# A new plan of all engines' orders in a fused Mamba mixer and gated FFN

### Which function is being tuned?

```python
def _attn(xn, W_in, conv_w, conv_b, Wx, dt_ln_w, b_ln_w, c_ln_w, Wdt, dt_bias, A, D_param, W_out):
    # H = 512, D = 1024, N = 16, K = 4, R = 32
    u, gate = jnp.split(xn @ W_in.T, 2, axis=-1)
    x = jnp.transpose(u, (0, 2, 1))
    x = jax.lax.conv_general_dilated(x, conv_w[:, None, :], window_strides=(1,), padding=[(K - 1, 0)],
                                     dimension_numbers=('NCH', 'OIH', 'NCH'), feature_group_count=D)
    u = jax.nn.silu(jnp.transpose(x, (0, 2, 1)) + conv_b)
    dt, Bm, Cm = jnp.split(u @ Wx.T, [R, R + N], axis=-1)
    dt, Bm, Cm = _rmsnorm(dt, dt_ln_w), _rmsnorm(Bm, b_ln_w), _rmsnorm(Cm, c_ln_w)
    delta = jax.nn.softplus(dt @ Wdt.T + dt_bias)

    def step(state, xs):
        d_t, B_t, C_t, u_t = xs
        state = jnp.exp(d_t[..., None] * A) * state + (d_t * u_t)[..., None] * B_t[:, None, :]
        return (state, jnp.einsum('bdn,bn->bd', state, C_t))
    _, ys = jax.lax.scan(step, init, xs)
    y = (jnp.swapaxes(ys, 0, 1) + u * D_param) * jax.nn.silu(gate)
    return y @ W_out.T

def _ffn(x, W_gate, W_up, W_down):      # fp16 weights, M = 1792
    h = jax.nn.silu(x @ W_gate.T) * (x @ W_up.T)
    return h @ W_down.T

x = hidden_states                       # (2, 1024, 512) float32
xn = _layernorm(x)
return x + _attn(xn, ...) + _ffn(xn, ...)
```

### What was edited?

New tables give every piece of side work another tick, and so every engine another order, with other PSUM banks; the work itself is the same. The head has 481 ticks instead of 513. In it the first two `Z` products come ahead of the third FFN product and of the first gate product; the statistics, the normalization and the transposes (`XT`) of the second chunk come earlier. SyncE issues the stores of `w_dn` at the tick of the last `UT` product of the first chunk, instead of at the ticks of the casts. The last gate product, before at ticks 8145 to 8148, has its four parts at 7650 to 7682.

```diff
--- before.py
+++ after.py
@@ -34,129 +34,129 @@
 
 TICK = 16
-FIRST, LAST = -513, 8406
+FIRST, LAST = -481, 8406
 
 SLOT = {
-    "DTT": (-108, 1574, 3621, 5732,),
+    "DTT": (-91, 1574, 3621, 5761,),
-    "GT": (-104, -98, -86, -73, 15, 21, 27, 34, 418, 449, 450, 451, 642, 673, 674, 675, 1217, 1218, 1219, 1220, 1313, 1314,
...
-        7681, 7682, 8145, 8146, 8147, 8148,),
+    "GT": (-46, -40, -34, -27, 47, 53, 97, 98, 385, 417, 418, 419, 611, 641, 642, 643, 1185, 1217, 1218, 1219, 1313, 1345,
...
+        7587, 7588, 7650, 7651, 7681, 7682,),
-    "LN.s": (-513, -505, -497, -489, -291, -275, -248, -220, 1465, 1497, 1593, 1625, 3513, 3609, 3673, 3705,),
+    "LN.s": (-481, -473, -465, -457, -391, -385, -379, -358, 1113, 1145, 1241, 1305, 3161, 3193, 3289, 3353,),
-    "LN.x": (-465, -460, -455, -449, -198, -189, -184, -178, 2369, 2385, 2386, 2401, 4417, 4433, 4434, 4449,),
+    "LN.x": (-433, -428, -422, -417, -271, -266, -261, -245, 1379, 1380, 1426, 1441, 3427, 3441, 3458, 3473,),
-    "SSM": (-207, -200, -194, -187, -181, -174, -168, -161, 1505, 1506, 1507, 1508, 1509, 1510, 1537, 1538, 3521, 3553, 3554,
...
+    "SSM": (-183, -177, -170, -164, -157, -151, -144, -138, 1444, 1445, 1473, 1474, 1475, 1476, 1477, 1478, 3493, 3494, 3521,
...
-    "UP": (-155, -142, -129, -61, 2, 98, 130, 132, 195, 225, 417, 481, 578, 676, 833, 1025, 1026, 1154, 1185, 1251, 1281, 1378,
...
+    "UP": (-129, -116, -59, -21, 24, 129, 130, 161, 194, 225, 355, 481, 515, 644, 801, 865, 1025, 1122, 1153, 1281, 1282, 1378,
...
-    "UT": (-418, -411, -405, -399, -393, -386, -380, -374, -368, -361, -355, -349, -343, -336, -330, -324, -318, -311, -305,
-        -299, -293, -286, -280, -274, -263, -256, -250, -244, -235, -229, -222, -216, 161, 162, 193, 194, 353, 385, 386, 387,
...
+    "UT": (-385, -379, -373, -367, -360, -354, -348, -342, -335, -329, -323, -317, -310, -304, -298, -292, -285, -279, -273,
+        -267, -260, -254, -248, -242, -235, -229, -223, -217, -210, -204, -198, -191, 162, 163, 164, 193, 321, 322, 353, 354,
...
-    "UT.1": (-381, -356, -330, -305, -279, -253, -225, -197, 249, 441, 569, 729, 1145, 1265, 1361, 1425, 2577, 2641, 2745,
...
+    "UT.1": (-349, -324, -298, -273, -248, -224, -199, -175, 249, 377, 537, 697, 1115, 1249, 1361, 1425, 2553, 2609, 2705,
...
-    "WD": (-427, -402,),
+    "WD": (-395, -370,),
-    "WP": (8001, 8002, 8003, 8004, 8005, 8006, 8081, 8082, 8083, 8084, 8085, 8086,),
+    "WP": (8001, 8002, 8003, 8004, 8005, 8006, 8097, 8098, 8099, 8100, 8101, 8102,),
-    "XT": (-442, -439, -435, -430, 97, 99, 129, 131, 2401, 2433, 2465, 2467, 4450, 4481, 4513, 4545,),
+    "XT": (-410, -406, -403, -398, -104, -87, -83, -72, 1921, 1953, 1955, 1956, 4001, 4034, 4035, 4065,),
-    "YB": (593, 641, 1090, 1153, 1697, 1699, 2145, 2146, 2627, 2689, 3169, 3234, 3650, 3682, 4193, 4194, 4705, 4707, 5249,
...
-        5313, 5698, 5700, 6241, 6242, 6753, 6785, 7362, 7409, 7746, 7777, 8263, 8266,),
+    "YB": (609, 610, 1089, 1121, 1729, 1731, 2114, 2145, 2689, 2690, 3201, 3233, 3681, 3713, 4193, 4225, 4769, 4770, 5282,
...
+        5314, 5698, 5699, 6273, 6274, 6721, 6785, 7377, 7409, 7746, 7777, 8263, 8266,),
-    "Z": (-92, -79, -67, -13, 547, 577, 1057, 1122, 1601, 1604, 2081, 2113, 2593, 2625, 3137, 3202, 3649, 3681, 4129, 4161,
...
+    "Z": (-78, -69, 18, 37, 561, 577, 1057, 1073, 1601, 1604, 2050, 2081, 2594, 2609, 3107, 3138, 3650, 3653, 4098, 4131, 4644,
...
-    "Z.e": (-83, -71, 1, 2, 545, 577, 1057, 1121, 1601, 1602, 2113, 2145, 2593, 2611, 3105, 3185, 3634, 3665, 4130, 4163, 4641,
...
+    "Z.e": (-69, -59, 17, 49, 545, 561, 1057, 1073, 1601, 1617, 2081, 2097, 2593, 2609, 3105, 3138, 3633, 3665, 4129, 4161,
...
-    "soft": (-64, 34, 609, 1154, 1649, 2161, 2641, 3201, 3681, 4194, 4673, 5281, 5793, 6227, 6754, 7393,),
+    "soft": (-52, 65, 578, 1121, 1666, 2131, 2643, 3169, 3681, 4209, 4722, 5281, 5793, 6225, 6737, 7361,),
...
 BANK_OF = {
-    "DTT": (1, 2, 2, 0,),
+    "DTT": (0, 1, 2, 1,),
-    "XT": (0, 1, 2, 0, 2, 0, 2, 2, 2, 2, 2, 2, 0, 0, 0, 0,),
+    "XT": (0, 1, 2, 0, 0, 1, 2, 1, 1, 0, 2, 0, 2, 0, 2, 0,),
-    "Z": (0, 1, 0, 2, 0, 1, 0, 0, 0, 1, 0, 0, 2, 2, 1, 1, 2, 1, 1, 1, 2, 0, 1, 1, 0, 1, 1, 1, 2, 2, 0, 0,),
+    "Z": (0, 2, 1, 1, 1, 1, 0, 2, 2, 0, 2, 0, 2, 1, 1, 1, 2, 2, 0, 0, 0, 2, 0, 0, 1, 0, 1, 1, 1, 1, 0, 1,),
@@ -437,7 +437,7 @@
                     sp.dma_start(wdn16, w_dn).then_inc(s_w16, 16)
                 if h == SLOT["DTT.e"][0]:
                     sp.dma_start(acc[:], x[0]).then_inc(s_acc, 16)
-                for i in now(h, "WD"):
+                for i in range(2 if h == SLOT["UT"][DT * HT - 1] else 0):
                     sp.wait_ge(s_wdn, i + 1)
                     rows = slice(i * WDN_M[0], i * WDN_M[0] + WDN_M[i])
                     sp.dma_start(wdn_rows[rows].rearrange("m p h -> p m h"),
```

More of the change, by code:

```diff
@@ L36 @@
 TICK = 16
-FIRST, LAST = -513, 8406
+FIRST, LAST = -481, 8406
 SLOT = {
[6 rows of a table removed]
-    "DN.a": (1009, 1010, 1905, 1906, 3225, 3226, 4065, 4066, 5393, 5394, 6209, 6210, 7313, 7314, 7961, 7962,),
-    "DTT": (-108, 1574, 3621, 5732,),
-    "DTT.e": (-102, 1570, 3617, 5731,),
[7 rows of a table removed]
[L57 to L62, removed]
-    "LN.s": (-513, -505, -497, -489, -291, -275, -248, -220, 1465, 1497, 1593, 1625, 3513, 3609, 3673, 3705,),
-    "LN.x": (-465, -460, -455, -449, -198, -189, -184, -178, 2369, 2385, 2386, 2401, 4417, 4433, 4434, 4449,),
-    "SSM": (-207, -200, -194, -187, -181, -174, -168, -161, 1505, 1506, 1507, 1508, 1509, 1510, 1537, 1538, 3521, 3553, 3554,
[L66 to L70, removed]
[6 rows of a table removed]
-    "UP.h": (-112, -110, -102, -7, 58, 129, 161, 217, 353, 385, 481, 545, 609, 673, 849, 1041, 1049, 1156, 1217, 1268, 1273,
[5 rows of a table removed]
-    "UP.t": (-140, -127, -113, -27, 33, 81, 145, 161, 225, 257, 433, 497, 593, 658, 833, 1025, 1041, 1153, 1217, 1265, 1281,
[5 rows of a table removed]
-    "UP.v": (-118, -115, -107, -15, 57, 121, 153, 185, 345, 377, 475, 537, 603, 665, 833, 1025, 1042, 1154, 1209, 1266, 1270,
[18 rows of a table removed]
-    "UT.c": (-390, -365, -339, -314, -289, -266, -235, -207, 209, 401, 529, 689, 1137, 1249, 1345, 1409, 2561, 2626, 2737,
-        2817, 2897, 3297, 3393, 3457, 4609, 4705, 4785, 4881, 4929, 5073, 5489, 5537,),
-    "UT.t": (-358, -333, -307, -277, -252, -223, -192, -173, 321, 489, 625, 769, 1185, 1282, 1379, 1442, 2610, 2674, 2769,
-        2851, 2961, 3330, 3426, 3490, 4642, 4740, 4833, 4914, 5009, 5154, 5522, 5571,),
-    "UT.u": (-351, -325, -300, -268, -242, -214, -185, -168, 354, 505, 641, 793, 1201, 1274, 1378, 1434, 2609, 2682, 2769,
-        2850, 2969, 3329, 3418, 3482, 4641, 4737, 4825, 4913, 5017, 5177, 5522, 5569,),
-    "WD": (-427, -402,),
-    "WE": (8278, 8291, 8303, 8316, 8328, 8341, 8353, 8366,),
-    "WE.a": (8289, 8314, 8339, 8364,),
[3 rows of a table removed]
-    "WO.a": (2337, 2338, 2521, 2522, 4369, 4370, 4545, 4546, 6401, 6402, 6657, 6658,),
-    "WP": (8001, 8002, 8003, 8004, 8005, 8006, 8081, 8082, 8083, 8084, 8085, 8086,),
-    "WP.a": (8065, 8066, 8187, 8191,),
-    "XH": (-418, 1571, 3761, 5905,),
-    "XH.l": (-378, -370, -362, -354, 1665, 1666, 1667, 1873, 3873, 3889, 3905, 3921, 5921, 5937, 5953, 5969,),
-    "XT": (-442, -439, -435, -430, 97, 99, 129, 131, 2401, 2433, 2465, 2467, 4450, 4481, 4513, 4545,),
-    "XT.e": (-437, -433, -429, -423, 98, 113, 129, 146, 2433, 2449, 2481, 2497, 4481, 4513, 4545, 4561,),
-    "YB": (593, 641, 1090, 1153, 1697, 1699, 2145, 2146, 2627, 2689, 3169, 3234, 3650, 3682, 4193, 4194, 4705, 4707, 5249,
-        5313, 5698, 5700, 6241, 6242, 6753, 6785, 7362, 7409, 7746, 7777, 8263, 8266,),
-    "YB.y": (593, 602, 1073, 1137, 1665, 1681, 2161, 2162, 2625, 2657, 3153, 3217, 3633, 3665, 4194, 4195, 4689, 4690, 5233,
[3 rows of a table removed]
-    "Z.e": (-83, -71, 1, 2, 545, 577, 1057, 1121, 1601, 1602, 2113, 2145, 2593, 2611, 3105, 3185, 3634, 3665, 4130, 4163, 4641,
-        4643, 5201, 5249, 5745, 5761, 6177, 6209, 6690, 6737, 7345, 7377,),
-    "du1": (-33, 81, 657, 1201, 1681, 2193, 2705, 3281, 3745, 4225, 4721, 5329, 5841, 6257, 6801, 7457,),
-    "soft": (-64, 34, 609, 1154, 1649, 2161, 2641, 3201, 3681, 4194, 4673, 5281, 5793, 6227, 6754, 7393,),
-    "soft.add": (-28, 65, 641, 1185, 1668, 2177, 2689, 3265, 3729, 4209, 4705, 5313, 5825, 6241, 6785, 7441,),
-    "ud": (-344, -319, 82, 97, 657, 659, 1089, 1105, 1681, 1697, 2193, 2209, 2689, 2690, 3137, 3153, 3649, 3650, 4226, 4241,
-        4738, 4739, 5185, 5186, 5681, 5697, 6258, 6273, 6786, 6801, 7265, 7266,),
-    "y.e": (561, 578, 1058, 1059, 1633, 1634, 2114, 2129, 2609, 2625, 3089, 3090, 3620, 3633, 4161, 4162, 4657, 4658, 5137,
-        5153, 5650, 5665, 6225, 6226, 6722, 6723, 7201, 7217, 7713, 7714, 8235, 8239,),
[6 rows of a table added]
+    "DN.a": (1017, 1018, 1921, 1922, 3201, 3202, 4001, 4002, 5401, 5402, 6241, 6242, 7297, 7298, 7953, 7954,),
+    "DTT": (-91, 1574, 3621, 5761,),
+    "DTT.e": (-85, 1570, 3617, 5745,),
```

(53 more changed lines are left out.)

### What did one profiled run look like?

One profiled execution on the slowest core, in us unless ns is written; L12 is line 12 of the kernel. 1 busy time (PEld: TensorE's weight loads), 2 busy tenths in 40 slices (PEclk: granted clock), 3 DMA queues, 4 the chain that ended last, 5 costly groups with the idle time before them and its releaser, 6 DMA issues.

```text
span 1139.9 us, 18875 instructions
## 1 busy us (share of the span) xinstructions
PE 1073.8 (94%) x5768; PEld 705.9 (62%) x5768; DVE 1012.5 (89%) x1300; ACT 647.2 (57%) x1149; POOL 1015.5 (89%) x625
## 2 busy tenths in 40 slices
PE   7789799999998999999899999899989999999997
PEld 4356555667565556667656566566765667667654
DVE  4558999999898899999989899989988898999993
ACT  4267474756656574564837575474665546465441
POOL 5139999988999997997999998899899999999992
PEclk9899899999999999999999999999999999999999
DMA  6457548555776775855576876675567787777784
GB/s 255 141 163 242 177 164 287 193 180 190 226 236 203 283 237 191 265 184 166 191 250 206 282 243 185 196 255 189 176 204 249 237 253 241 259 230 216 237 279 128
DMA packets 131684, 247.67 MB, mean 217 GB/s; under 512 B 15456, under 2 KB 15584, under 8 KB 130560
## 3 DMA queue, kind: packets, MB, share of 16 engines
q10 hardware_dynamic: 72576, 132.15, 36.9%
q1 hardware_dynamic: 59008, 114.32, 29.8%
HBM read 238.28 MB, written 8.13 MB: 216 GB/s over the span
## 4 chain that ended last, share of the span: by engine, by line
PE 34%; POOL 5%; DVE 4%; issue 4%; ACT 4%; DMA 1%; ACTq 1%; POOLq 0%; DVEq 0%; SPq 0%
PE pS L990 8%; PE pY L909 7%; PE pS L938 7%; PE pS L978 6%; POOL unit L476 3%; PE pS L1002 3%; DVE unit L755 2%; POOL unit L467 2%; PE pS L949 1%; ACT pA L579 1%; DVE unit L745 1%; ACTq L602 1%; DMA crow<-c_rows 1%; PE pS L1011 0%; ACT L676 0%
## 5 line engine op out<-in xcount | busy, mean ns | idle before, releaser
L476 POOL TENSOR_TENSOR unit<-unit,crow 128x1024 f32<-128x1024 f32 x256 | 605.3, 2365 | 44.1 <-ACT state L587 23.7
L579 ACT ACTIVATE pA<-delta,amat 128x512 f32<-128x512 f32 x512 | 352.5, 691 | 233.3 <-DVE unit L755 224.8
L755 DVE TENSOR_TENSOR_SCAN unit<-pA,state,unit 128x512 f32<-128x512 f32 x256 | 320.9, 1275 | 19.2 <-POOL unit L467 9.2
L755 DVE TENSOR_TENSOR_SCAN unit<-pA,unit 128x512 f32<-128x512 f32 x256 | 305.9, 1214 | 31.8 <-ACT pA L579 17.8
L467 POOL TENSOR_TENSOR unit<-du,brow 128x512 f32<-128x512 f32 x256 | 327.5, 1279 | 0.1
L909 PEld LDWEIGHTS pY<-ident,unit 128*128 128x128 f32 x2048 | 235.3, 142 | 114.4 <-POOL unit L476 59.8
L909 PE MATMUL pY<-ident,unit 128*128 128x128 f32 x2048 | 272.6, 276 | 22.2 <-POOL unit L476 21.4
L938 PE MATMUL pS<-xnT,win 128*128 128x512 f32 x512 | 245.1, 609 | 15.4 <-issue 12.0
L978 PE MATMUL pS<-xhi,wgu 128*128 128x256 f16 x896 | 202.2, 274 | 9.3 <-DVE gs L802 3.7
L990 PE MATMUL pS<-wd,hf 128*128 128x512 f32 x448 | 206.8, 598 | 0.7 <-DVE hf L856 0.6
L978 PE MATMUL pS<-xlo,wgu 128*128 128x256 f16 x896 | 202.2, 274 | 0.0
(11 more groups left out here) (94 smaller groups left out, 790.4 us busy)
## 6 DMA issues: line engine op xcount, KB each, us to landing
brow<-b_rows ACTq DMA_DIRECT2D x252, 256.0 KB, 3.9
crow<-c_rows ACTq DMA_DIRECT2D x252, 256.0 KB, 4.5
wgu<-w_gu SPq DMA_DIRECT2D x112, 256.0 KB, 4.5
wd<-wdn_rows SPq DMA_DIRECT2D x112, 256.0 KB, 4.6
wd<-w_out SPq DMA_DIRECT2D x68, 256.0 KB, 4.8
win<-w_in SPq DMA_DIRECT2D x64, 256.0 KB, 5.3
acc<-x SPq DMA_DIRECT2D x4, 1024.0 KB, 7.4
xin<-x SPq DMA_DIRECT2D x3, 1024.0 KB, 7.6
```

The lines of the kernel that those rows point to most:

```text
L476: pool.tensor_tensor(unit[:, s % UNITS], unit[:, s % UNITS], crow[:, s % CROWS].unsqueeze(1).broadcast_to([P, Q, T]), ALU.mult).then_inc(s ...
L579: act.activation(pA[j][:], delta[:, k % 2, j], ACT.Exp, scale=amat[:, Q * p + j, n:n + 1]).then_inc(s_exp[j], 1)
L755: dve.tensor_tensor_scan(unit[:, s % UNITS, j], pA[j][:], unit[:, s % UNITS, j], first, ALU.mult, ALU.add).then_inc(s_scan[j], 1)
```

### How long did it take before?

| | |
|---|---|
| median of 3 runs | 1139.91 us (1139.1 to 1142.42) |
| the profiled execution, its own time | 1141.78 us |
| its span in the profile | 1139.9 us |
| TensorE matmul busy | 1073.8 us (94%) |
| VectorE busy | 1012.5 us (89%) |
| GpSimd busy | 1015.5 us (89%) |
| ScalarE busy | 647.2 us (57%) |
| mean share of the DMA engines in 600 to 850 us | 66% |

### What was predicted before the run?

It took TensorE and GpSimd as nearly full in the middle (96% and 94%) and the stretch before the first scan as serial. Savings of 7.8 + 1.5 + 1.7 + 1.0 = 12.0 us gave 1128.0 us, range 1121 to 1135.

### Faster or slower?

The edit saved 1.3% of the run time.

The kernel after takes 1124.62 us, median of four runs (1124.11 to 1125.56); the kernel before, beside it, 1139.51 us (four runs, 1136.75 to 1142.42). The ratio is 0.987, 95% interval 0.9844 to 0.9896: 14.9 us faster. The spans of the two profiled executions are 1139.9 and 1123.8 us, 16.1 us apart.

The account below looks back on a forecast made before the run.

Parts of the forecast that it names:

- The main cause: Serial head: weight copies queued behind stores of w_dn, which wait for GpSimd's casts; TensorE stands still 12.0 us.
- How much of the pause comes back: Head, fourth input product: 7.8 of 12.0 us return, as VectorE does the second chunk's statistics ahead of the first tap.
- The slow clock: Head, first matmuls after the pause: 0.86 us apart instead of 0.43, costing about 2.5 us; shorter wait returns 1.5 us.
- The first delta ahead of gate and up products: Head: first two Z products no longer alternate with the first gate product, saving 1.7 us.
- The end: Last chain: a 3.44 us gate product ahead of the last state sums moves to the nearly full middle; 1.0 us counted.
- The middle: Middle: no gain counted; the strongest opposing way was 2.5% more waits over 1,000 us, 25 us, giving 1153 us.

### Why was the prediction right?

The time of 1124.6 us lies inside the range, 1121 to 1135 us, around a forecast of 1128.0 us, and the direction was right. The main cause, weight copies queued behind the stores of `w_dn`, was named rightly; of the other terms two gave less than forecast and two gave more, and the sum of 12.0 us was 2.9 us short of the gain of 14.9 us. That it came so near is in part luck. In the spans the head (up to the first product with `c` on GpSimd) gave 7.2 us where 7.8 + 1.5 + 1.7 = 11.0 us had been forecast, and the 256 steps and the tail (from the last of these products to the end) gave 8.9 us where 1.0 us had been: the two misses partly cancel.

**Main cause: the stores' place in SyncE's queue.** Before, the weight copies for the input products of tiles 4 to 8 were issued behind the stores of `w_dn`, and these waited for GpSimd's casts. TensorE stood still for 12.00 us in the serial head. With the stores alone moved behind the last of these copies, and everything else of the old plan kept, the kernel took 1127.31 us against 1141.29 us, ratio 0.9871 (0.9851 to 0.989), where the whole change has 0.987 (0.9844 to 0.9896). With the stores alone put back ahead of the copies in the new plan it took 1133.09 us, ratio 0.9924 (0.9905 to 0.9943). The Trainium skill, in "DMA: Bandwidth & Descriptors", in the section "Anatomy of one DMA — SWDGE (gpsimd) path", says that DMA engines do not wait on semaphores and that any such wait is made by the issuing sequencer before dispatch. By that rule, one wait ahead of a copy holds up every copy behind it in program order, and the trace agrees: the first of five copies that wait on no cast was issued at 25.28 us before and at 15.97 us after. (That section follows a copy issued by GpSimd; here SyncE issues them.)

The wait for the casts is only a part of it, though, and the prediction did not name the other part, the stores' own transfer. In the kernel before, TensorE was done with its third tile at 22.95 us, and the first of the five copies was issued at 25.28 us but landed only 9.6 us later, when TensorE started. What SyncE issued just there (KB each, us from issue to landing), and the window from 27 to 33 us (length, busy us of PE, PEld, DVE, ACT, POOL with counts, PE clock, DMA share, GB/s):

```profile
wdn_rows<-unit SPq DMA_DIRECT2D x1, 1536.0 KB, 9.3
win<-w_in SPq DMA_DIRECT2D x1, 256.0 KB, 9.6
```

```profile
27.00:33.00 6.00, 0.00 (x0) 0.00 (x0) 0.00 (x0) 0.00 (x0) 2.29 (x3) 0.50 1.03 352
```

The DMA engines are full (a share of 1.03), with 2,048 and 1,536 KB of stores ahead of the copy. In the kernel after, the six such weight copies between 10 and 60 us landed after 2.6 us in the median; one of them, issued at 43.91 us behind the moved stores, took 9.2 us. So 2.3 us of the pause passed before the copy was issued, and by an estimate from these landing times (9.6 - 2.6) about 7 us of it went to the stores' bytes. No run moved the wait without the bytes, so the shares are not shown.

**How much of the pause comes back: right.** The prediction held that 7.8 us of the 12.0 us return, because the new plan puts the layer-norm statistics of the second chunk ahead of VectorE's first tap of the convolution, where they wait for the chunk's input. The fourth tile started at 27.53 us instead of 34.95 us, 7.4 us earlier, with 4.72 us of pause left, released by VectorE. With these statistics put late again the pause was gone and the kernel took 1119.53 us, ratio 0.9807 (0.9781 to 0.9833) to the kernel before; its head was 7.2 us shorter than that of the kernel after, and steps and tail were the same within 0.2 us. This explains why the same store move is worth 14.0 us in the old plan and 6 to 7 us in the new one: the new plan takes about 7 us of it back itself.

**The slow clock: mis-sized, 1.5 us forecast, none measured.** The step said that a shorter wait gives back part of the slow matmuls. The windows of before and then of after, in the same columns, show otherwise:

```profile
34.90:40.00 5.10, 5.05 (x7) 2.27 (x8) 0.00 (x0) 0.00 (x0) 0.00 (x0) 0.55 0.14 55
```

```profile
27.50:32.80 5.30, 5.27 (x7) 2.22 (x8) 4.15 (x6) 2.75 (x6) 2.98 (x6) 0.51 0.00 0
```

Behind 12.0 us of pause and behind 4.7 us alike, the granted clock is near half, the lower of the two levels (1.2 of 2.4 GHz), for about 5 us, and costs some 2.5 us. With the statistics late, and so without a pause, the clock was 1.00 from 12 to 40 us, and the eight input products took 27.8 us:

```profile
12.00:40.00 28.00, 28.00 (x71) 12.51 (x69) 20.23 (x33) 14.40 (x33) 10.78 (x6) 1.00 0.72 264
```

The Trainium skill, in "TensorE: Matmul & The Clock Gate", in the section "What's actually happening", says that the gate's ratio follows how busy the engine has been, with a half-rate and a full-rate state; the clock of these windows agrees.

**The first delta ahead of gate and up products: mis-sized, 1.7 us forecast, next to nothing measured.** The first two delta (`Z`) products now come ahead of the first gate product and the third FFN product, and the first scan did profit: in two kernels with no pause (the old plan with the stores alone moved, the new plan with the statistics late) it started at 63.8 us in the new order and at 66.7 us in the old one. But the first product with `c` on GpSimd started at 69.7 us in the new order and at 69.5 us in the old one. What the step left out is what stands behind the first scan. ScalarE in the kernel after, timeline from 72 to 78 us:

```profile
72.47 0.69 ACT L579 ACTIVATE pA<-delta,amat 128x512 f32<-128x512 f32 x1 [0.46 <-DVE unit L755]
75.27 0.69 ACT L669 ACTIVATE relu<-pS,dtb 128x512 f32<-128x512 f32 x1 [2.12 <-PE pS L963]
...
75.86 0.68 ACT L670 ACTIVATE delta<-pS,dtb 128x512 f32<-128x512 f32 x1
76.43 0.19 ACT L587 COPY state<-unit 128x2 f32<-128x2 f32 x1
```

The copy of the state, which the product with `c` needs, is queued behind the relu of the third `Z` product. That waits 2.12 us for TensorE, and TensorE's `Z` product waited 2.5 us for the gate's product on VectorE, which the new order puts between the two halves of the first step. The lead of the first scan is handed over to side work.

**The end: mis-sized, 1.0 us forecast, 4.1 us measured.** The step took the gate product's 3.44 us out of the last chain but expected the full middle to charge for most of it. The tail, from the last product with `c` to the end, went from 23.1 to 19.0 us, and stayed at 23.2 us in the old plan with the stores moved. With the gate product put back to the end of the new plan, the tail was 24.8 us (with a wait of its own, as the product there shared a PSUM bank with the next transposes), while the 256 steps took 1027.6 us instead of 1027.9 us: the middle charges next to nothing.

**The middle: not in the sum, 4.8 us measured.** The prediction left the new orders of the middle at zero. The stretch of the 256 steps takes 1032.7 and 1031.7 us in the two kernels with the old orders, and 1027.9, 1028.1, 1027.6 and 1027.9 us in the four with the new ones, whatever the head does. So the new orders of the middle save 3.6 to 5.1 us. By the starts of GpSimd's products with `c`, the saving stands in the third of the four chunks of tokens: it takes 267.3 and 265.4 us in the two kernels with the old orders and 260.9 to 261.3 us in the four with the new ones. The first two chunks take 527.7 and 526.8 us against 528.1 to 528.7 us, and the fourth 237.7 and 239.5 us against 238.2 to 238.9 us. GpSimd's waits ahead of these products fall from 44.1 us before to 39.9 us after. Which of the hundreds of moved pieces does it was not tried and stays open.

The sum of the spans: head 7.2, middle 4.8, tail 4.1, together 16.1 us. All of the head's share comes from the shorter pause; the clock and the first delta give nothing that lasts.

### What carries over to other kernels?

On a queue that issues copies for several streams, look for a copy that waits on a semaphore, or moves much, ahead of small copies that could go: the small ones pay for its wait and for its bytes, and in a serial head that lands on TensorE. Moving two such stores behind them alone was worth nearly as much here (14.0 us) as the new plan of everything. When the same plan puts work that waits for a late input in front of the first link of that chain, it takes part of the gain back (here half), so place such work behind the link that others wait for. Count a lead at the point where the steady part begins to be paced (here the first product with `c`, not the first scan), and split a result by such marks into head, middle and tail, each of which here stayed within 1 us when only another one was changed.

### What did the runs show of the hardware?

A pause of TensorE of 4.7 us cost the same stretch at half clock, about 5 us, as one of 12.0 us. I had expected the price to fall with the pause. Over the last 4.5 us of the short pause (23.0 to 27.5 us) the mean granted clock was still 0.82, in the long pause of the kernel before 0.50 from 27 to 33 us; the matmuls that followed ran at 0.51 and 0.55.

A copy of 256 KB issued right behind 3,584 KB of stores landed after 9.6 us (9.2 us for one behind the same stores in the kernel after), where the median of such copies in the head of the kernel after was 2.6 us.
